# Products of ones in two more gaps of TensorE, ahead of batch 1's second turn and of the first slot turn

## What was changed

The table FILL gets two entries: twelve products ahead of the turn of batch 1's second layer (first half), and fourteen ahead of the first turn of slots. The call that issues the latter is new and stands after the stage's waits for its bank and ahead of its wait for the slots. Twelve products also stand behind the waits for their bank and ahead of the wait for the normalised tokens. Nothing else changes.

```diff
-FILL = {("weights", 0, 0): 12, ("turn", 0, 0): 1, ("turn", 0, 3): 3, ("turn", 0, 4): 6, ("turn", 0, 5): 2, ("count", 0, 0): 6}
+FILL = {("weights", 0, 0): 12, ("turn", 0, 0): 1, ("turn", 0, 3): 3, ("turn", 0, 4): 6, ("turn", 0, 5): 2, ("count", 0, 0): 6,
+        ("turn", 1, 2): 12, ("slots", 0, 0): 14}
...
                 if g == 4 and b + 2 < B:
                     pe.wait_ge(x_added, step(b + 2, 0))
+                fill("slots", b, g, bank[g % 3])
                 pe.wait_ge(slots_loaded[g], nth(b, 16, 16))
                 for j in range(4):
```

## The program it belongs to

```
for i in range(2):                       # time mix, two layers, per batch of 1024 tokens of 128 features
    n = layer_norm(x) * ln_w[i] + ln_b[i]
    k, v, r = n @ Wk[i].T, n @ Wv[i].T, sigmoid(n @ Wr[i].T)
    state_t = 0.95 * state_{t-1} + 0.05 * (k * v)_t      # scan over tokens
    x = x + (r * states) @ Wo[i].T
x = layernorm(h + x)
logits = x @ router_w + router_b         # 8 experts, top 2, capacity 307 slots for an expert
slots = scatter(x, position of each token in its expert)
o = silu((slots @ w_fc + b_fc) * (slots @ w_gate + b_gate)) @ w_proj + b_proj
out = layernorm(x + sum of p_k * o[the two slots of the token])
```

## Where the time went without the edit

| | |
|---|---|
| median of 3 runs | 360.77 us (360.67 to 362.88) |
| the profiled execution's own time | 361.08 us |
| its span | 359.4 us |
| TensorE matmuls busy | 324.9 us (90%) |
| VectorE busy | 266.8 us (74%) |
| GpSimd busy | 193.0 us (54%) |
| ScalarE busy | 169.4 us (47%) |
| mean granted TensorE clock | 0.978 |

### One profiled run, no edit

One profiled execution on the slowest core, in us unless ns is written; L12 is line 12 of the kernel. 1 busy time (PEld: TensorE's weight loads), 2 busy tenths in 40 slices (PEclk: granted clock), 3 DMA queues, 4 the chain that ended last, 5 costly groups with the idle time before them and its releaser, 6 DMA issues.

```text
span 359.4 us, 7208 instructions
## 1 busy us (share of the span) xinstructions
PE 324.9 (90%) x2338; PEld 285.0 (79%) x2338; DVE 266.8 (74%) x888; ACT 169.4 (47%) x312; POOL 193.0 (54%) x204
## 2 busy tenths in 40 slices
PE   6969794959999999999999999999999999988990
PEld 2656553549988979999879699999999889978890
DVE  6699899597866777978788778988445788676524
ACT  1635533526453544554535455545455453545304
POOL 4164258761054463224453865855777555878762
PEclk9999998798999999999999999999999999999996
DMA  7938943342003114211111545213137512111152
GB/s 198 242 61 129 279 132 103 100 108 60 21 22 107 32 52 121 77 37 34 49 44 32 184 118 124 67 38 103 59 100 206 85 29 61 35 50 42 46 169 74
DMA packets 61248, 32.63 MB, mean 91 GB/s; under 512 B 15995, under 2 KB 58823, under 8 KB 61210
## 3 DMA queue, kind: packets, MB, share of 16 engines
q1 hardware_dynamic: 55322, 23.43, 26.8%
q0 software_dynamic: 4256, 7.94, 7.7%
q10 hardware_dynamic: 1632, 0.79, 0.8%
HBM read 19.01 MB, written 13.69 MB: 91 GB/s over the span
## 4 chain that ended last, share of the span: by engine, by line
PE 54%; DVE 16%; issue 11%; POOL 8%; DMA 5%; ACT 3%; POOLq 0%; DVEq 0%; SPq 0%; ACTq 0%
PE ps_o L777 16%; POOL slot_rows L1515 5%; DVE prod L1309 3%; PE bank L621 3%; PE bank L631 2%; PE pair0g L760 2%; PE bank L633 2%; PE bank L738 2%; PE pair1g L760 2%; PE bank L601 2%; DMA slot_in<-slot_rows 2%; DVE kv_sb L1125 2%; PE pair0g L762 2%; PE pair0g L761 2%; PE ps_o L574 1%
## 5 line engine op out<-in xcount | busy, mean ns | idle before, releaser
L777 PE MATMUL ps_o<-proj_sb,hidden 128*104 128x128 f32 x768 | 96.3, 273 | 1.1 <-DVE o_sb L1321 1.0
L1515 POOL DMA_INDIRECT slot_rows<-x_rows,row_to x64 | 72.7, 1136 | 41.9 <-DVE prod L1309 24.7
L777 PEld LDWEIGHTS ps_o<-proj_sb,hidden 128*104 128x104 f32 x768 | 90.1, 170 | 2.6 <-ACT hidden L973 1.4
L1567 POOL DMA_INDIRECT picked<-expert_rows,row_from x48 | 50.0, 1041 | 35.4 <-DVE prod L1309 24.8
L966 ACT ACTIVATE gate_s<-pair0g,bgate_sb 128x308 f32<-128x308 f32 x64 | 33.1, 517 | 72.7 <-PE pair0g L762 71.2
L1309 DVE SCALAR_TENSOR_TENSOR prod<-pair1h,bfc_sb,gate_s 128x308 f32<-128x308 f32 x64 | 34.1, 534 | 22.8 <-ACT gate_s L966 22.6
L973 ACT ACTIVATE hidden<-prod 128x616 f32<-128x616 f32 x64 | 45.5, 711 | 9.2 <-DVE prod L1309 9.1
L1491 POOL TENSOR_TENSOR rstd<-shifted,power 128x4 f32<-128x4 f32 x24 | 25.3, 1055 | 37.3 <-DVE shifted L1078 37.1
L1309 DVE SCALAR_TENSOR_TENSOR prod<-pair0h,bfc_sb,gate_s 128x308 f32<-128x308 f32 x64 | 34.1, 533 | 14.8 <-ACT gate_s L966 13.9
L966 ACT ACTIVATE gate_s<-pair1g,bgate_sb 128x308 f32<-128x308 f32 x64 | 32.9, 514 | 24.6 <-PE pair1g L762 24.0
L760 PE MATMUL pair1g<-slotT_hi,gate_hi 128*128 128x308 f32 x64 | 26.1, 408 | 3.2 <-DVE prod L1309 3.1
(11 more groups left out here) (236 smaller groups left out, 744.0 us busy)
## 6 DMA issues: line engine op xcount, KB each, us to landing
slot_in<-slot_rows SPq DMA_DIRECT2D x20, 260.0 KB, 3.7
expert_rows<-o_sb SPq DMA_DIRECT2D x24, 156.0 KB
x_in<-in_L_attn_h SPq DMA_DIRECT2D x4, 512.0 KB, 5.6
x_rows<-in_L_ffn_w_gate SPq DMA_DIRECT2D x8, 256.0 KB, 3.9
x_rows<-in_L_ffn_w_c_fc SPq DMA_DIRECT2D x8, 256.0 KB, 4.1
proj_sb<-in_L_ffn_w_c_proj SPq DMA_DIRECT2D x8, 256.0 KB, 5.3
out<-picked SPq DMA_DIRECT2D x12, 128.0 KB, 2.8
slot_rows<-slot_in SPq DMA_DIRECT2D x5, 260.0 KB, 6.8
```

The source lines that it names most:

```text
L777: mm = nc.tensor.matmul(ps_o[0:PART, P * part:P * part + P], hidden[:, e % 2, c, PART * part:PART * part + PART], proj_sb[:, e, c, :], sta ...
L1515: nc.gpsimd.indirect_dma_start(out=slot_rows, out_offset=bass.IndirectOffsetOnAxis(ap=row_to[:, c:c + 1], axis=0), in_=x_rows[:, b, c // K ...
L1567: nc.gpsimd.indirect_dma_start(out=picked[:, j, k, :], out_offset=None, in_=expert_rows[b % 2], in_offset=bass.IndirectOffsetOnAxis(ap=row ...
```

## On the chip

Change in run time: +0.68%.

The changed kernel took 364.48 us (median of 22 runs, 359.85 to 365.97), the kernel before 360.89 us (22 runs, 359.59 to 363.65). The ratio is 1.0068, with a 95% interval of 1.0046 to 1.0091: slower by 0.7%. The ratio compares the means and leaves out four runs of the changed kernel that count as slow, over 1.5% above its fastest. The profiled execution took 365.23 us with a span of 363.5 us, 4.1 us above the span before.

A forecast was written before the change was run, and what follows sets the result against it. GpSimd's scatters and the slot load were taken to bound the head, nearly continuously busy TensorE the rest. About 1.0 us gained with the clock held, or 0.3 if lost, stood behind the forecast of 359.8 us, range 358.9 to 361.1.

The forecast's parts named there:

- the twelve products hold the clock behind the first gap: Head, 3.98 us wait for normalised tokens: twelve products take 2.9 us, about 1.1 stays idle, full clock probably holds.
- TensorE then reaches the slots some 2.5 us earlier: Head, before the slots: 6.1 us at half clock shrink by up to 3 us, TensorE arrives about 2.5 us earlier.
- this becomes a longer second gap: Head, TensorE's 3.68 us wait for slots: nearly all the earlier arrival lengthens it, to about 6.2 us.
- the clock probably holds behind the fourteen products: Head, wait for slots: fourteen products take 3.4 us, some 2.7 stay idle, between 1.76 (clock held) and 3.68 (lost).
- The other case, clock lost: Behind the wait for slots: the full clock is not kept and about 0.3 us of gain is left.
- What a held clock is worth there, about 1.0 us: Behind the wait for slots: 2.9 us at half clock become 1.45, of which about 1.0 is passed on.
- behind the head TensorE merely carries the difference to the end: From the slots to the end: TensorE is nearly continuously busy and carries the gain of about 1.0 us through.
- The way to the slower side that was named: Inside expert work: clock drop comes later, lasts 6.1 us instead of 2.9; half the extra 3.2 gives 362.4 us.

## Review

### Why the prediction was wrong

The prediction took the head for the only place where the time could change and said 359.8 us, with a range of 358.9 to 361.1. The measured 364.48 us lies above it, on the slower side.

**The main cause.** The added products lengthen TensorE's instruction stream by 52 instructions (26 matmuls, 26 weight loads). The stream is loaded during the run in pieces of 16 KB over a queue of its own, which the profile counts on the same 16 DMA engines as the data; with 52 instructions more the pieces come at other times. The piece that came at 246.8 us comes at 244.6, and the one that came at 348.6 us at 343.4, and both now fall into transfers that the kernel waits for. A store of finished rows near 243 us lands in 3.6 us instead of 2.3, which holds up a gather, the scatters behind it, and the slots of the last batch by 2.36 us. The last return near 342 us takes 4.57 us instead of 2.52. A third piece goes the other way: it had fallen into a store near 298 us, which lands in 3.1 us in the kernel before and in 2.0 in the changed one; most of the 1.4 us given back near 312 us comes from there.

With 52 more instructions at the start and neither fill, the kernel took 363.89 us, 0.56% more than before (0.16 to 0.96%), and the store near 243 us again took 3.5 us. With both fills and 204 further instructions, 256 more than before in all, the pieces lay outside the store near 243 us and the return, these took 2.2 and 2.54 us, and the time was 361.53 us, 0.9992 of before (0.9962 to 1.0022). In all six profiles that were taken, each of the two stores is long where a packet of the instruction queue lies in it (3.5 and 3.6 us near 243, 2.9 to 3.1 near 298) and short where none does (2.2 to 2.3 and 2.0).

The Trainium skill, "Runtime: NRT & Kernel Launch", section "Instruction fetch mechanics", says that instructions are refilled in blocks of 16 KiB, 256 instructions, over a DMA queue that the sequencer drives, and that crossing a boundary is mostly hidden. The trace agrees on the size (0.31 MB in 19 packets, and 20 packets with 256 instructions more). For the store that it met the load was not hidden, by 1.3 us, and there the measurement decides. The Trainium skill, "DMA: Bandwidth & Descriptors", section "Queues, rings and completion order", says that a DMA engine goes round between its queues and drains a whole packet before it switches. By that rule a transfer with a share on that engine ends later by about the packet's time; the traces agree roughly in size, with 1.55 us for the packet at the last return and 2.05 us lost there.

**Step by step.**

- That the twelve products hold the clock behind the first gap: right in the changed kernel's profile, 1.00 from 62.5 to 66.5 us where it had been 0.50. It was luck in part: in three other kernels with a fill of the same length there the clock was 0.76 from 60 to 67 us, against 1.00 here and 0.52 before.
- That TensorE then reaches the slots some 2.5 us earlier, and that this becomes a longer second gap: right here. The gap began at 72.82 instead of about 75.4, and the slots came when the scatters allowed.
- That the clock probably holds behind the fourteen products: wrong in the likeliest case. 3.35 us stayed idle instead of the 2.7 estimated, since the fill took 3.19 us and not 3.4 and the slots came 0.30 us later, and the clock was 0.50 from 80.9 to 83.8 as before. The other case, clock lost, had been named, with 0.3 us gained; the experts in fact started 0.26 us late, 0.19 of it from a delay that stood at 20 us, ahead of both fills.
- What a held clock is worth there, about 1.0 us: somewhat too large as far as it was measured. With both fills in place, but each four products of ones replaced by one f32 product of about the same time, the clock was 1.00 there, and the first product of the experts came 2.07 us after the last load of slots on its chain, instead of 2.80 at half clock: 0.73 us. With 76 more small products behind the fourteen the experts started 1.08 us earlier, but there the scatters had ended earlier too.
- That behind the head TensorE merely carries the difference to the end: this is the step that failed, and the one that cost the range. It carries a shift in time, as the 1.08 us showed, which stood until the last batch, but the change also moved the loads of the instruction stream, to which the prediction gave no time at all. Two of these loads fell into the store near 243 us and the last return, and less the 1.4 us given back they account, with the low clock behind the return, for some 3.8 of the 4.1 us of the profiled execution (all but the 0.26 of the head).
- The way to the slower side that was named, a longer stretch at half clock inside the experts for 362.4 us, didn't happen there. A stretch at the low clock did come (0.51 from 350.4 to 353.8 us), behind the prolonged last return.

What stays open: the trace does not name the DMA engine that carried a packet. That the load and the late end of a transfer shared one engine is inferred, for the return from the two of its packets that came only after the load had ended, for the store near 243 us from the slow rest behind it. Nor do the runs tell how often each collision happens: one execution of each kernel was profiled, and the changed kernel's runs spread from 359.85 to 365.97 us. In the profile with 52 more instructions at the start the piece near 343 us missed the return and met the load behind it, which took 5.3 to 5.5 us instead of 4.0 to 4.5. The cause of the 0.19 us of delay at 20 us, and of the rest of the 0.30 us by which the slots came later, is not known.

### What to carry to other kernels

Added or removed instructions moved the later loads of that engine's instruction stream here, so a change of the head can cost, or give back, microseconds far behind it (150 us and more here): look in the trace for packets of the instruction queues inside the transfers that the chain waits for, before the change itself is judged. To tell the change from the moved loads, lengthen the stream alone, or by a whole piece (256 instructions here). And a fill that keeps the clock must be measured against the gap as it will be once earlier fills have made TensorE faster: here the first fill lengthened the second gap by some 2.5 us, and the second filled 3.19 us of it.

### What the hardware showed that was not expected

- One packet of 16 KB on an instruction queue went with 1.3 us more on a store of two times 128 KB (869 packets, 2.3 to 3.6 us) and 2.05 us more on the last return (2.52 to 4.57 us). The kernel before had paid for one too, 1.1 us on the store near 298 us (3.1 us, and 2.0 without the packet).
- Products of the same length in the same gap kept the clock in one execution and not in another. Twelve products for 2.75 us with 1.30 us idle behind them were followed by a clock of 1.00 (62.5 to 66.5 us) in the changed kernel, and by 0.66 over 61 to 66 us in the kernel with 204 further instructions, here with the same fill:

```profile
55.86 2.75 PE L575 MATMUL bank<-ones 128*128 128x512 bf16 x12
59.91 0.66 PE L602 MATMUL bank<-ident,normed 128*128 128x128 f32 x4 [1.30 <-DVE normed L1104]
...
61.00:66.00 5.00, 4.80 (x11) 2.38 (x12) 1.74 (x4) 2.28 (x4) 3.78 (x5) 0.66 0.68 209
```
